# Gated attention block: row statistics from accumulators, the mask scaled on ScalarE, and every engine's order one tile deeper

**Profile.** How to read it: one execution, slowest core, us unless ns; L and a number is a source line. 1 busy time by engine, 2 the same in 40 slices (tenths; PEclk the granted TensorE clock), 3 DMA queues, 4 the chain that set the end, 5 groups by cost and what they waited for, 6 DMA issues and landing times.

```text
span 403.3 us, 7581 instructions
## 1 busy us (share of the span) xinstructions
PE 285.4 (71%) x1997; PEld 246.2 (61%) x1997; DVE 360.8 (89%) x1773; ACT 245.2 (61%) x592; POOL 282.6 (70%) x495
## 2 busy tenths in 40 slices
PE   1374668495977878786768777786968687785843
PEld 0144465495966767684758576675857486775732
DVE  5989999849979999989999899989999989989853
ACT  3587947626557675757576666758576656652532
POOL 6593768367677878788796888787878978665411
PEclk9996666568599989889988989889889888998976
DMA  7870202002020202002020202020020200000001
GB/s 224 217 228 3 63 2 63 2 0 64 2 63 2 63 14 61 18 2 64 14 64 15 63 15 63 15 52 27 11 67 1 64 15 1 15 2 14 15 13 40
DMA packets 26730, 17.53 MB, mean 43 GB/s; under 512 B 3592, under 2 KB 26684, under 8 KB 26687
## 3 DMA queue, kind: packets, MB, share of 16 engines
q1 hardware_dynamic: 26687, 17.05, 15.4%
HBM read 14.95 MB, written 2.10 MB: 42 GB/s over the span
## 4 chain that ended last, share of the span: by engine, by line
DVE 30%; PE 26%; POOL 16%; issue 11%; ACT 9%; ACTq 0%; POOLq 0%; DVEq 0%
DVE wk L1108 13%; PE ps_a L673 9%; DVE top L1102 9%; POOL hid L421 4%; PE ps_o L704 4%; PE ps_b L734 3%; DVE negmax L1092 3%; POOL ex L413 2%; POOL rstd L390 2%; PE ps_o L637 2%; PE ps_b L617 2%; PE ps_s L602 2%; ACT ziT L910 2%; POOL keep L407 2%; DVE stats L1116 1%
## 5 line engine op out<-in xcount | busy, mean ns | idle before, releaser
L1108 DVE MATCH_REPLACE8 wk<-top,wk 128x154 f32<-128x154 f32 x384 | 111.7, 308 | 0.0
L673 PEld LDWEIGHTS ps_a<-diag,hid 128*128 128x128 f32 x672 | 96.6, 226 | 1.5 <-issue 0.2
L673 PE MATMUL ps_a<-diag,hid 128*128 128x128 f32 x672 | 95.9, 309 | 0.0
L1102 DVE MAX8 top<-wk 128x8 f32<-128x154 f32 x384 | 88.6, 306 | 0.0
L870 ACT ACTIVATE ex<-ps_s,negmax 128x154 f32<-128x154 f32 x128 | 48.0, 388 | 44.5 <-DVE negmax L1092 44.5
L421 POOL TENSOR_TENSOR hid<-hraw,dqrow 128x1024 f32<-128x1024 f32 x14 | 33.0, 2358 | 34.4 <-ACT dqrow L963 34.4
L602 PE MATMUL ps_s<-kbd,qT 128*128 128x308 f32 x128 | 46.2, 490 | 11.5 <-ACT ex L870 11.0
L602 PEld LDWEIGHTS ps_s<-kbd,qT 128*128 128x128 f32 x128 | 25.5, 222 | 19.6 <-ACT ex L870 12.8
L1108 DVE MATCH_REPLACE8 wk<-top,wt 128x154 f32<-128x154 f32 x128 | 37.1, 305 | 0.0
L1092 DVE TENSOR_REDUCE negmax<-ps_s 128x4 f32<-128x616 f32 x32 | 25.5, 797 | 12.5 <-PE ps_s L602 12.5
L637 PEld LDWEIGHTS ps_o<-vmain,exT 128*128 128x128 f32 x256 | 36.3, 218 | 0.0
(11 more groups left out here) (145 smaller groups left out, 664.4 us busy)
## 6 DMA issues: line engine op xcount, KB each, us to landing
wt<-in_fside_Bx8xSxS_dram SPq DMA_DIRECT2D x15, 616.0 KB, 4.3
out_dram<-res SPq DMA_DIRECT2D x16, 128.0 KB, 1.7
xs<-in_x_dram SPq DMA_DIRECT2D x1, 1792.0 KB, 9.4
hid<-in_L_ffn_w_dram SPq DMA_DIRECT2D x1, 1024.0 KB, 8.5
hid<-in_L_ffn_w_dram SPq DMA_DIRECT2D x2, 512.0 KB, 9.3
wt<-in_fside_Bx8xSxS_dram SPq DMA_DIRECT2D x4, 154.0 KB, 3.1
xs<-in_x_dram SPq DMA_DIRECT2D x1, 256.0 KB, 3.8
ctx_main<-in_ctx_dram SPq DMA_DIRECT2D x1, 256.0 KB
```

The source lines that it names most:

```text
L673: mm = pe.matmul(y[:, c * P:c * P + P], hid[:, c, col + k:col + k + P], diag[:, c, k], start=False, stop=(k == 2 and c == 4 * n + 3))
L1102: step(dve.max(top8[:, h], src[:, u, h]))
L1108: ins = dve.match_replace(wk[:, u, h], top8[:, h], src[:, u, h], KNOCKED)
```

**Starting point.**

| what | value |
|---|---|
| time, median of 3 runs | 406.08 us (403.76 to 406.67) |
| profiled execution, time / span | 405.13 / 403.3 us |
| granted TensorE clock, mean | 0.85 |
| busy, PE / VectorE / ScalarE / GpSimd | 285.4 / 360.8 / 245.2 / 282.6 us |
| shares of the chain that ended last | DVE 30%, PE 26%, POOL 16%, issue 11%, ACT 9% |
| in 172 to 194 us: DVE / ACT / POOL / PE busy | 20.22 / 14.90 / 18.02 / 16.46 of 22 us |
| in 376 to 403 us: DVE / ACT / POOL / PE busy | 15.75 / 9.74 / 5.26 / 13.91 of 27 us |

**Computes.**

```python
# layernorm: (x - mean) / sqrt(var + 1e-5)
scores = einsum('bhqd,bhkd->bhqk', qh, kh)          # 8 heads of 32, q = layernorm(x), k = v = ctx (154 rows)
probs = softmax(scores)
rank = argsort(argsort(-attention_weight))          # (2, 8, 1024, 154)
probs = probs * (rank < 32)
probs = probs / (sum(probs) + 1e-5)
out = einsum('bhqk,bhkd->bhqd', probs, vh)          # (2, 1024, 256)
out = (out - mean) * rsqrt(var + 1e-5) * gamma + beta
x = x + tanh(g_xattn) * out
# feed-forward on layernorm(x); bit_linear rounds each row of x to 8 bits and w to -1, 0, 1
h = bit_linear(layernorm(x), w1)                    # 256 -> 1024
h = depthwise_conv1d(h, conv_w, conv_b)             # 3 taps along the sequence
h = silu(h)
x = x + tanh(g_ffn) * bit_linear(h, w2)             # 1024 -> 256
```

**Change tried.** Row sums and variances: the attention product on VectorE now also accumulates its row sum, GpSimd makes the mean of it, and ScalarE makes the variance with an accumulated Square; for the result's rows ScalarE makes both. The last tile (attention) and the last two (result) keep bn_stats. ScalarE scales the mask of a whole tile in one instruction, where GpSimd did it in two. In the loop attention's output, the second half of the scores, the convolution and what follows them are ordered one iteration later. Behind the loop the last four tiles use ScalarE's Silu in place of tanh and a VectorE product, and tile NT-3's shared taps go to GpSimd and TensorE.

```diff
+            def keep_mask(t):                                   # ScalarE
+                act.wait_ge(top_done, 2 * t + 2)
+                since(act, keep_done, 2 * t)
+                act.activation(keep[:], wk[:, t % 2], ACT.Copy, scale=UNKNOCK).then_inc(mask_done, 1)
...
+            def attention_variance(t):                          # ScalarE
+                act.wait_ge(aroot_done, t + 1)
+                act.activation(scratch1[:], att[:], ACT.Square, scale=D ** -0.5, bias=amean_root[:],
+                               accum_out=var1[:]).then_inc(rstd_in[1], 1)
+
+            def result_sum(t):
+                act.wait_ge(x1_done, t + 1)
+                act.activation(scratch2[:], xs[:, t], ACT.Copy, accum_out=rsum[:]).then_inc(rsum_done, 1)
+
+            def result_variance(t):
+                act.wait_ge(rroot_done, t + 1)
+                act.activation(scratch2[:], xs[:, t], ACT.Square, scale=D ** -0.5, bias=rmean_root[:],
+                               accum_out=var2[:]).then_inc(rstd_in[2], 1)
...
+            def silu(y):
...
+                act.activation(z_of(y)[:], y_ps(y), ACT.Silu).then_inc(z_done, 1)
...
             def keep_top(t, g):                                 # GpSimd
-                pool.wait_ge(top_done, 2 * t + g + 1)
-                pool.tensor_scalar(keep[:, heads], wk[:, v, heads], UNKNOCK, 1.0, ALU.mult,
-                                   ALU.mult).then_inc(mask_done, 1)
-                pool.wait_ge(mask_done, 2 * t + g + 1)
+                pool.wait_ge(mask_done, t + 1)
...
+            def attention_mean(t):                              # GpSimd; result_mean is its twin
+                pool.wait_ge(o_used, t + 1)
+                pool.tensor_tensor(amean[:], asum[:], mean_col[:], ALU.mult).then_inc(amean_done, 1)
+                pool.wait_ge(amean_done, t + 1)
+                pool.tensor_tensor(amean_root[:], amean[:], root_col[:], ALU.mult).then_inc(aroot_done, 1)
...
             def attention_out(t):                               # VectorE
...
-                dve.tensor_tensor(att[:].rearrange("p (h d) -> p h d", h=H), o_ps[:, :, 0:DH],
-                                  rden[:].unsqueeze(2).to_broadcast([P, H, DH]), ALU.mult).then_inc(o_used, 1)
-                dve.wait_ge(o_used, t + 1)
-                norm_stats(att[:], 1)
+                dve.scalar_tensor_tensor(out=att[:].rearrange("p (h d) -> p h d", h=H), in0=o_ps[:, :, 0:DH], scalar=1.0,
+                                         in1=rden[:].unsqueeze(2).to_broadcast([P, H, DH]), op0=ALU.mult,
+                                         op1=ALU.mult, accum_out=asum[:]).then_inc(o_used, 1)
+                if t == LAST:
+                    dve.wait_ge(o_used, t + 1)
+                    norm_stats(att[:], 1)
...
             def one(i):                                         # VectorE's iteration
-                t, r, s, u = i - 1, i - 2, i - 5, i % 2
-                if live(r):
-                    result_stats(r)
-                if live(s):
-                    largest_mid(s)
+                t, r, s, u = i - 1, i - 2, i - 4, i % 2
+                if live(r):
+                    attention_out(r)
...
                 largest(0, u, 0, i == 0)
                 k1 = n[0]
+                if live(t):
+                    row_max(t, 1)
...
                 knock_out(0, u, k0)
-                if live(r):
-                    largest_in(r)
...
                 largest(2, u, k1)
                 k1 = n[0]
+                if live(r):
+                    largest_in(r)
                 knock_out(2, u, k0)
-                row_max(i, 0)
-                if live(t):
-                    attention_out(t)
...
                 largest(3, u, k1)
-                knock_out(3, u, k0, range(HG))
-                row_max(i, 1)
-                knock_out(3, u, k0, range(HG, H))
+                if i < LAST:
+                    row_max(i, 0)
+                else:
+                    attention_out(t)
+                knock_out(3, u, k0)
+                if live(s) and i < LAST:
+                    largest_mid(s)
...
             def one(i):                                         # TensorE's iteration
-                t, r, s, y, f = i - 1, i - 2, i - 5, i - 3, i + 1
+                t, r, s, y, f = i - 1, i - 2, i - 5, i - 4, i + 1
+                if live(y):
+                    convolve(y, 1)
+                if live(s):
+                    turn_zi(s)
+                if live(y):
+                    convolve(y, 0)
                 if live(i):
                     scores(i, 0)
...
+            convolve(NT - 4, 1, (0, 1))                         # TensorE, behind the loop
+            exT_turn(LAST, 1)
             exT_turn(LAST, 0)
-            exT_turn(LAST, 1)
+            attend(LAST, 1)
             attend(LAST, 0)
-            attend(LAST, 1)
+            convolve(NT - 4, 0, (0, 1))
...
```

More of the change, by code:

```diff
@@ L89, in gated_block @@
         att = sb("att", [P, D])
+        asum = sb("asum", [P, 1])
+        amean = sb("amean", [P, 1])
+        amean_root = sb("amean_root", [P, 1])
+        var1 = sb("var1", [P, 1])
         att2 = sb("att2", [P, D])
@@ L99, in gated_block @@
         nshift = sb("nshift", [P, 1])
+        rsum = sb("rsum", [P, 1])
+        rmean = sb("rmean", [P, 1])
+        rmean_root = sb("rmean_root", [P, 1])
+        var2 = sb("var2", [P, 1])
         shifts = sb("shifts", [P, 3])
@@ L246, in gated_block @@
         att2_done = sem("att2_done")
+        amean_done = sem("amean_done")
+        aroot_done = sem("aroot_done")
+        pool_taps = sem("pool_taps")
+        rsum_done = sem("rsum_done")
+        rmean_done = sem("rmean_done")
+        rroot_done = sem("rroot_done")
         att_in = sem("att_in")
@@ L289, in gated_block @@
         ADDED = NT - 5
+        SILU = NT - 4
+        MEASURED = ((), (LAST,), (LAST - 1, LAST))
         def live(t):
@@ L508, in bias_rest, with taps, one @@
                 pool.tensor_tensor(cbrow[:], cbrow[:], cbias[:], ALU.subtract).then_inc(cb_rest, 1)
-            for i in range(-1, NT):
-                t, r, f, s, z_of, done = i - 1, i - 2, i + 1, i - 5, i - 4, i - 6
-                if live(t):
-                    keep_top(t, t % 2, 0)
+            def taps(s, ks):
+                pool.wait_ge(hid_done, s + 2)
+                col = s * P + 2 * batch(s)
+                for c in range(4 if 1 in ks else 0):
+                    pool.tensor_scalar(hraw[:, c], hid[:, 4 + c, col + 1:col + 1 + P], cw[:, 4 + c, 1:2], cbcol[:, 4 + c:5 + c],
+                                       ALU.mult, ALU.add).then_inc(pool_taps, 1)
+                for k in ks[-1:]:
+                    pool.wait_ge(pool_taps, 4 + k)
+                    pool.tensor_tensor(hraw[:, 4:8], hid[:, 4:8, col + k:col + k + P],
+                                       cw[:, 4:8, k:k + 1].to_broadcast([P, 4, P]), ALU.mult).then_inc(pool_taps, 1)
+                    pool.wait_ge(pool_taps, 5 + k)
+                    pool.tensor_tensor(hraw[:, 0:4], hraw[:, 0:4], hraw[:, 4:8], ALU.add).then_inc(pool_taps, 1)
+            def one(i):
+                t, r, s, y, done, f = i - 1, i - 2, i - 5, i - 4, i - 6, i + 1
+                if live(i - 3):
+                    rescale_hid(i - 3)
+                if live(r):
+                    attention_mean(r)
+                if live(s):
+                    scale_mid(s)
+                if live(r):
+                    make_rstd(r, 1)
+                    shift_mean(r, 1, att_in)
+                if live(t):
+                    add_beta(t)
+                if live(r):
+                    add_attention(r)
+                    result_mean(r)
+                if live(t):
+                    keep_top(t, 0)
+                if i == 1:
+                    bias_rest(0)
                 if live(r):
@@ L529, in _ @@
                     shift(f)
-                if i == 1:
-                    bias_rest(0)
                 if live(r):
                     scale_diagonal(r)
-                if live(done):
-                    add_output(done, done % 2)
-                if live(r):
-                    rescale_hid(r)
-                if live(z_of):
-                    twice_silu(z_of)
+                if live(done) and i < LAST:
+                    add_output(done)
+                if i == LAST:
+                    add_beta(LAST)
+                if live(y):
+                    twice_silu(y)
+                if live(f + 1):
+                    mean_root(f + 1)
                 if i == 0:
@@ L543, in _ @@
                     bias_rest(1)
[L544 to L547, removed]
+            for i in range(-2, NT):
+                one(i)
+            attention_mean(LAST - 1)
+            rescale_hid(LAST - 2)
+            make_rstd(LAST - 1, 1)
+            add_output(NT - 7)
             make_rstd(LAST - 1, 2)
-            add_beta(LAST)
             scale_in(LAST - 1)
             scale_diagonal(LAST - 1)
-            scale_mid(NT - 5)
             make_rstd(LAST, 1)
```

(205 more changed lines are left out.)

199 lines of the change are left out of this document (109 added, 90 removed).

**Predicted.** VectorE was taken to set the loop's pace, busy 360.8 of 403.3 us, with a 47.5 us chain ending the kernel. The sum 406.1 - 16.5 - 11 + 4 = 382.6 gave 383 us, range 368 to 397.

**Effect.** New time over old: 0.9653, so faster.

The changed kernel takes 390.08 us (median of 4 runs, 388.91 to 390.84), the kernel before beside it 404.92 us; the ratio is 0.9653 with a 95% interval of 0.959 to 0.9715. The profiled run took 390.02 us, its span is 388.2 us. Times in this document are medians of all executions of a kernel; the ratios leave out the slower executions that a kernel sometimes has.

The account below looks back on a forecast made before the run.

Parts of the forecast that it names:

- The statistics: In the loop, bn_stats and bn_aggr leave VectorE for most tiles: 17.5 us less, 1 us for accumulators, net 16.5 us.
- The waits: VectorE's waits for scores and attention's product, 11.3 and 5.5 us: the order one tile deeper removes 11 of 16.8.
- ScalarE's room: In the loop, ScalarE takes on 3.3 us per tile, about 18 of a tile's 20 us; 3 us of new waits charged.
- The forecast's other side: If 5 of ScalarE's 7 us waits per tile remain, its tile takes 23 us, kernel 420; slower by over 1%: 0.10.
- The mask: On ScalarE, per tile: 1232 columns, estimated at 1.27 us from the 1024-column copy, counted within the 3.3 us of new work.
- The end: Behind the loop: three VectorE silu steps of 1.2 us leave the chain, a table load and a convolution come: +1 us.

**Why the prediction was right, and where 7 us of it went.**

The kernel became 14.8 us faster, 390.08 against 404.92 us; forecast were 383 us, 23 us faster. The direction was right, and so was the main mechanism, work taken from VectorE; one term of the sum was not.

**The statistics.** Forecast were 16.5 us off VectorE, the engine that sets the pace. By the rows, its bn_stats and bn_aggr fell from 19.3 to 1.8 us, and 1.3 us of accumulator readings came: 16.2 us net. No row before had a price for such a reading; the forecast's 0.06 us measured 0.08. The main cause of the gain is this work: in the ten regular tiles (5 to 14) VectorE's work fell by 11.3 of the 16.0 us gained there, from 209.95 to 198.64 us, and a tile from 21.96 to 20.36 us. With the statistics put back on VectorE, all else as changed, a tile took 21.97 us again, and the whole kernel 399.67 us, a ratio of 0.9802 to the kernel before instead of 0.9653. The accumulators' net is thus about 6 us by the ratios (0.0149 x 407) and 10.0 us by the spans of the profiled runs (398.2 to 388.2): 16 us won in the regular tiles, the rest lost in the first ones. Of the 16, 11.1 us are VectorE's work and 4.9 its idle time; TensorE's granted clock there was 0.80 with the statistics put back and 0.89 in the changed kernel, and whether that made these waits stays open.

**The waits.** This is the step that failed. VectorE waited 16.8 us for scores and for the attention's product, and the forecast was: "I expect 11 of the 16.8 to go". The wait for scores fell from 11.3 to 2.0 us, but that for the product rose from 5.5 to 11.2, and a third, for the result's normalised row, from 1.0 to 7.4. VectorE's idle time over the whole span rose by 2.7 us, from 42.5 to 45.2. In the regular tiles it did fall, by 4.7 us. In the first five tiles nothing came of it: tile 5 started at 116.68 us before and at 115.70 after. With the statistics on VectorE, deeper order and mask kept, it started at 109.87: order and mask together bring some 6.8 us there, and the accumulators take 5.8 back. The trace shows how: in iteration 3 ScalarE's list holds eight copies of keys, which wait 3.6 us for TensorE, and a cast of a bias row, both ahead of the result's row sum. GpSimd stands 8.1 us for that sum, the masked weights stand behind it, and VectorE waits 5.6 us; tile 3 takes 27.3 us. With the statistics on VectorE the copies stand in the same place and wait 3.3 us, but no row sum stands behind them, and tile 3 takes 21.6 us. With only these copies and the cast moved behind the first product's input, accumulators kept, tile 3 took 21.3 us and the kernel 382.87, a ratio of 0.9385.

**ScalarE's room.** Forecast were 3.3 us of new work per tile, about 18 of a tile's 20 us in all, and 3 us of new waits. The work is right (1.24 us for the mask, 0.6 to 0.7 for each pass); ScalarE is busy for 16.9 of a regular tile's 20.4 us. The forecast's other side, that ScalarE's waits remain and the kernel becomes slower, did not happen in the deeper order. It did in the old order, with the old end: with the accumulators alone the kernel took 463.25 us, with the mask on ScalarE alone 440.37, with both 450.46, all slower than the 406 to 407 us beside them. With the accumulators alone, the row sum lies behind ScalarE's exponentials, GpSimd waits 2.6 us per tile for it at the head of its list, and VectorE 3 us per tile for the result's row. The prediction added statistics, order and new work as terms that do not touch each other; in the runs the order, with the places that the steps have in it, decided whether ScalarE could take the work without a loss. Another place in the old order was not tried.

The Trainium skill, Perfetto Trace Analysis, section Optimizing Scalar/DVE Operations, says that with VectorE saturated it may make sense to move some work to ScalarE. This case's runs agree for the deeper order, where moving the statistics made the kernel 9.6 us faster (399.67 to 390.08 us), and show the opposite for the old one, where the same move, with the mask on ScalarE in both, made it 10.1 us slower (440.37 to 450.46 us).

**The mask.** The prediction counted it as load on ScalarE only. With the mask back on GpSimd, all else as changed, the kernel took 406.66 us: the whole gain was gone. GpSimd was not full (181.1 of 214.3 us in the regular tiles); in one such tile the two instructions lengthen its chain from the attention's mean to the masked weights from 10.4 to 12.0 us, TensorE's waits for those weights go from 8.2 to 34.3 us, and VectorE's for the product from 11.2 to 24.2. The forecast gave no reason why the gain should hang on the mask or on the order; as far as it does, its direction was right by luck.

**The end.** Forecast was +1 us. The last tile took 1.70 us more and the stretch behind it 0.23 more. Silu from one instruction saves four VectorE steps (the forecast counted three in the chain), and a table load and a further tile's convolution are added; no run separated these, so the parts stay open.

**What to carry to other kernels.**

Work taken from the busiest engine pays its full time only if its new owner has it ready when the busiest engine asks: here moving the statistics was worth about -10 us in one order and +10 us in the other, and ScalarE's busy share, 66% of the regular tiles before the move, told neither. An engine that works through a list in order is a chain, so look ahead of the moved step in that list, above all for one-off work of the first tiles that itself waits for something; moving such copies back gave another 7 us. When a wait is to be removed, ask which wait of the same engine ends next: the one for scores went, and those for the product and the normalised row took its place.

**What the runs showed of the hardware.**

A VectorE product with an accumulator took 424 ns for 256 columns, the same as without; only the reading of it, 82 ns, is added, and in tile 10, for one, it starts together with the next MAX8, at 217.04 us. The change to the silu table is one row of 1.28 us on ScalarE, with the first silu 10 ns behind it (timeline of the changed kernel):

```profile
360.22 0.27 ACT L1082 ACTIVATE dqrow<-ps_s 128x128 f32<-128x128 f32 x1
360.51 1.28 ACT L1025 ACT_TABLE_LOAD   x1
361.80 1.02 ACT L1025 ACTIVATE th<-ps_a 128x1024 f32<-128x1024 f32 x1
```

The Trainium skill, ScalarE: Activation LUTs, section What ACT_TABLE_LOAD costs, gives about 1283 ns for the load, and this trace agrees; it adds about 1380 ns of drain per switch, of which this trace shows nothing on either side of the load, so here the measurement decides.
